# Soft-rope attention: the order of the spare bank's products and the maxima within a part of a step

## The diff under test

In each part TensorE now runs the transposes of the maxima and the spare bank's products ahead of the maxima's products. VectorE takes the bank's result ahead of the maximum.

```diff
         for r, part in places():
             g, v = pair_at(r), pair_at(r - PV_LAG)
+            G_ = group_turned(r, part)
+            if G_ is not None:
+                turn_maxima(G_)
+            through_bank(r, part)
             if g is not None:
                 maxima(g, part)
             now = scores_at(r, part)
             for s, c in now[:-1]:
                 scores(s, c)
-            G_ = group_turned(r, part)
-            if G_ is not None:
-                turn_maxima(G_)
-            through_bank(r, part)
             if v is not None:
                 weighted(v, part)
             for s, c in now[-1:]:
@@ vector
             if part == 2 and v is not None and bank_idle:
                 with_queries(v)
+            from_bank(r, part)
             if g is not None:
                 maximum(g, part)
-            from_bank(r, part)
             if part == 2 and v is not None and not bank_idle:
                 with_queries(v)
```

## The computation

```python
# layer 0: soft-rope attention, 16 heads of 8, 4 nodes per head
q, k, v = (x @ Wq), (x @ Wk), (x @ Wv)            # by heads
node_probs = softmax(x @ Wr)                       # [B, H, S, 4]
expected_pos = cumsum(node_probs, axis=2) - node_probs
pos = clip(expected_pos, 0, 1023)                  # cos and sin interpolated at pos
cos_w = einsum('bhsk,bhskd->bhsd', node_probs, cos); sin_w = the same with sin
q_r = q * cos_w + rotate_half(q) * sin_w; k_r likewise
scores = q_r @ k_r.T * SCALE + log(node_probs @ node_probs.T + 1e-8), causal
out = softmax(scores) @ v @ Wo
x = layernorm(x + out)
# layer 1: two local-attention layers (8 heads of 64, window 64, rotary xpos) with gated FFNs
x = layernorm(x + L0_ffn(x))
```

## Baseline

| | before |
|---|---|
| median of 3 runs | 1272.43 us (1270.94 to 1274.25) |
| profiled execution, own time | 1271.69 us |
| its span | 1269.9 us |
| TensorE busy (share of span) | 1161.6 us (91%) |
| VectorE busy | 913.7 us (72%) |
| ScalarE busy | 678.3 us (53%) |
| GpSimd busy | 553.4 us (44%) |

### Its profile

The page is one execution under the profiler, slowest core; times in us unless marked ns, Lnnn a source line. Parts: engine busy times, 40 slices in busy tenths (PEclk is TensorE's granted clock), DMA queues, the critical chain, the costliest instruction groups (busy, mean ns, idle before and its releaser), DMA issues. The chain is left out here.

```text
span 1269.9 us, 33188 instructions
## 1 busy us (share of the span) xinstructions
PE 1161.6 (91%) x13643; PEld 600.8 (47%) x13643; DVE 913.7 (72%) x1503; ACT 678.3 (53%) x1076; POOL 553.4 (44%) x637
## 2 busy tenths in 40 slices
PE   5467999999999998998999999999999999999987
PEld 3223333333333333335556555655565556555554
DVE  7999797979786666756677667767766686677535
ACT  4325757666665554644455445544554565555443
POOL 2055446363635310456544554454446435544400
PEclk8677999999999999999899999999999999999999
DMA  2532436262524343005101220122022112202210
GB/s 64 122 98 40 100 61 131 41 138 47 118 58 92 92 122 94 18 1 133 49 26 32 56 55 18 40 56 56 13 52 64 40 34 56 56 12 54 56 27 17
DMA packets 60913, 77.51 MB, mean 61 GB/s; under 512 B 9010, under 2 KB 46684, under 8 KB 59740
## 3 DMA queue, kind: packets, MB, share of 16 engines
q1 hardware_dynamic: 59932, 74.61, 24.6%
q10 hardware_dynamic: 832, 0.79, 0.4%
HBM read 40.28 MB, written 19.92 MB: 47 GB/s over the span
## 5 line engine op out<-in xcount | busy, mean ns | idle before, releaser
L1899 POOL TENSOR_TENSOR b_W<-b_W,b_rot 128x512 f32<-128x512 f32 x128 | 160.6, 1274 | 261.4 <-DVE b_rot L1798 261.4
L603 DVE TENSOR_REDUCE a_mN<-ps 128x2 f32<-128x256 f32 (+3 forms) x256 | 202.5, 817 | 52.6 <-PE ps L399 52.2
L761 ACT ACTIVATE a_E<-ps 128x768 f32<-128x768 f32 (+1 forms) x192 | 168.8, 879 | 133.2 <-PE ps L425 130.4
L439 PE MATMUL ps<-a_E,a_v 128*36 128x512 f32 (+3 forms) x1024 | 178.0, 447 | 15.6 <-DVE a_Ot L623 8.7
L1260 PE MATMUL ps<-b_w_qkv,b_hT 128*128 128x512 f32 x384 | 184.7, 612 | 1.1 <-DVE b_v L1735 0.8
L1797 DVE TENSOR_TENSOR b_W<-ps,b_tab 128x512 f32<-128x512 f32 x128 | 87.9, 687 | 111.4 <-ACT b_sq L1556 111.2
L1546 ACT ACTIVATE b_E<-ps 128x512 f32<-128x512 f32 x128 | 69.4, 594 | 153.7 <-PE ps L1227 153.6
L1853 POOL TENSOR_TENSOR b_W<-b_W,b_rn 128x512 f32<-128x512 f32 x128 | 129.9, 1042 | 1.9
L393 PE MATMUL ps<-a_k,a_q 48*64 48x128 bf16 (+3 forms) x1024 | 78.9, 308 | 25.4 <-DMA a_k<-split_rows 15.9
L1260 PEld LDWEIGHTS ps<-b_w_qkv,b_hT 128*128 128x128 f32 x384 | 66.8, 189 | 73.2 <-issue 72.7
L439 PEld LDWEIGHTS ps<-a_E,a_v 128*36 128x36 f32 x1024 | 45.6, 112 | 113.5 <-issue 63.8
(11 more groups left out here) (250 smaller groups left out, 2354.7 us busy)
## 6 DMA issues: line engine op xcount, KB each, us to landing
a_Pq<-kept_probs SPq DMA_DIRECT2D x128, 72.0 KB
b_v_even<-b_v SPq DMA_DIRECT2D x16, 520.0 KB, 5.2
b_v_even<-b_v SPq DMA_DIRECT2D x16, 390.0 KB, 6.4
split_rows<-a_s SPq DMA_DIRECT2D x16, 384.0 KB, 2.8
a_q<-split_rows SPq DMA_DIRECT2D x32, 192.0 KB, 4.6
a_k<-split_rows SPq DMA_DIRECT2D x28, 192.0 KB, 5.4
split_rows<-a_s SPq DMA_DIRECT2D x16, 256.0 KB, 2.1
b_xT<-xs SPq DMA_DIRECT2D x16, 256.0 KB, 3.0
```

The costliest lines, as they stand in the source:

```text
L439: last = pe.matmul(ps[64 * e:64 * e + NODES * AUG, PV, P * j:SEQ], v2[:, j, at:at + NODES * AUG], E[g % 2][:, e, E_OFF[j]:E_OFF[j] + E_COL ...
L603: dve.tensor_reduce(mN[G_ % 2][:, i, 2 * pp:2 * pp + 2], ps[:, first:first + 2, off:off + P * i + P], AX_X, ALU.max).then_inc(S["max_sb"], 1)
L761: act.activation(E[g % 2][:, :, CHUNK_OFF[c]:CHUNK_OFF[c] + n], ps[:, S0:S0 + 2, 0:n], ACT.Exp, scale=SCALE_A).then_inc(S["E_sb"], 1)
L1899: pool.tensor_tensor(w, w, r, ALU.add).then_inc(S["add_sb"], 1)
```

## Forecast, written ahead of the run

The prediction took TensorE to set the end in the soft-rope steps. Score waits fall 3 us, waits before the maxima's products 1 us, about 1 us returns as Ot waits: -3 us of 1272.4, forecast 1269.5 us, range 1264 to 1277.

## On the chip

The edit cost 1.0% of the run time.

The kernel after the change takes 1286.03 us (1284.22 to 1286.54, 4 runs), against 1272.34 us before (4 runs). The ratio is 1.0103, 95% interval 1.009 to 1.0116: 13.7 us slower.

What follows compares the result with a forecast made beforehand.

Steps and rivals of the forecast that it cites:

- What it moves is their readers' start: In parts with a bank product: same products reordered; bank's readers start under 1 us earlier, the maxima's about 1.1 us later.
- The bank's readers start earlier: ScalarE takes the bank ahead of its exponentials, so an earlier bank frees it for the exponential the next scores await.
- 3 us of the waits for the exponentials: TensorE's idle time before the score products (L419), up to 560 us: 3 us of 14.8 us go.
- 1 us of those before the maxima's products: TensorE's waits for VectorE before the maxima's products, up to 560 us: 1 us of 8.9 us goes.
- Waits for Ot grow by 1 us: Before the weighted sums (L439), where Ot is free just in time: about 1 us comes back as Ot waits.
- The way to a slower time: Later maxima on VectorE delay Ot and the maxima's banks; 26 Ot waits growing 0.25 us add 6.5 us; slower: chance 0.2.

Runs made afterwards that it cites:

- run 192: Not a label: "put into the run 192 times" means one 64x64 bf16 product added per group of maxima's products to the kernel before; 1273.55 us, ratio 1.0009.

## Afterwards

### Why the prediction was wrong

It forecast 1269.5 us, with 1264 to 1277 as its range, and the kernel took 1286.0 us. Main cause: the new order of TensorE's products splits a run of 64x64 products that overlapped. In the kernel before, the scores of one part and the maxima of the next stood side by side, and the second started 0.03 us after the first, inside it. The change puts a product over all 128 rows between them, which starts 0.16 us after. From the first weighted sums to the last that happens 95 times more often than before (284 against 189), and 95 x 0.14 us is 13.3 us, by this count nearly all of the 13.7 us lost. The profile counts this time as busy: TensorE's busy time grew by 14.7 us.

Point by point:

- *"TensorE runs the same products in a part ... in the other order. What it moves is their readers' start."* This step failed: the sum has no term for the order itself, which has a price of its own. Added to the kernel before at the head of the maxima's products, in 192 places, a product of 16 columns over the full array cost 22.0 us more than the same one in 64x64 form (1295.5 against 1273.6 us). Made fp32, the 64x64 product cost 6.1 us more, so the shape in the array counts for much more than the data type. In TensorE's busy time of the stage the two come to 42.2 and 13.6 us, since fewer waits took up part of both. The Trainium skill says in "TensorEngine Tiling (Array Packing)", section "Key Properties", that changing the tiling mode drains TensorE. The gap of 0.16 us against 0.03 us agrees. How much of it is draining and how much the weight load of the 128-row product, which starts no earlier than the product itself, these runs don't separate.
- *The bank's readers start earlier, and 3 us of the waits for the exponentials and 1 us of those before the maxima's products go.* The direction was right, the sizes weren't: the first fell by 0.9 us (14.8 to 13.9), the second by 2.8 us (8.9 to 6.1). That the sum, 3.7 us, is near the 4 us forecast is luck. The 2.8 us lie ahead of the first weighted sums, where other waits grew, and the kernel after reaches those only 0.6 us earlier (98.2 against 98.8 us).
- *Waits for Ot grow by 1 us.* Right in direction, too small: 3.8 us (8.7 to 12.5). Ot is what VectorE makes of the finished weighted sums; it frees their bank for the next pair. In the kernel after, ahead of the weighted sums of step 38, VectorE's maximum of 1.23 us starts behind a bank product and the maxima's products, and Ot right behind the maximum. TensorE waits 0.61 us for it (rows below the list), against 0.24 us at the same place before.
- *The way to a slower time: late maxima, at 1279 us.* Its mechanism exists and isn't the main one. With VectorE's order changed alone the kernel took 1277.8 us, 5.5 us more than before, nearly all of it where VectorE waited for a bank product ahead of a maximum that was ready. But the two halves don't add up. With TensorE's order changed alone the kernel took 1314.7 us, so given that order VectorE's new one saves 28.7 us: the single spare bank must be emptied before TensorE comes back to it at the head of the next part. The products of q and k waited 17.6 us for that with TensorE's order alone, and 1.2 us with both.

The maximum, Ot and the weighted sums of step 38 in the kernel after:

```profile
340.15 1.23 DVE L603 TENSOR_REDUCE a_mN<-ps 128x2 f32<-128x1024 f32 x1 [1.40 <-PE ps L399]
341.29 0.68 DVE L623 TENSOR_TENSOR a_Ot<-ps,a_Pq 128x512 f32<-128x512 f32 x1
342.12 0.63 PE L439 MATMUL ps<-a_E,a_v 128*36 128x512 f32 x2 [0.61 <-DVE a_Ot L623]
```

From the first weighted sums to the last, TensorE idles 38.1 us before and 37.9 us after, so the gains and losses in waits cancel. It is busy 418.9 us before and 434.0 us after; with its order alone changed 434.4, with VectorE's alone 418.9. The split run is seen singly in the stretches from one group of weighted sums to the next: 67 of 191 grew by 0.11 to 0.19 us, and in each of them the order holds exactly one more place where a 128-row product follows a small one.

A kernel that keeps the bank product early and the run whole, by moving the weighted sums ahead of the maxima's products, has no more such places than the kernel before, and TensorE is busy 421.2 us in that stage. It took 1303.5 us all the same, since TensorE's waits for Ot rose to 35.1 us. Whether some order has both the early bank and an early Ot stays open; none was tried.

### What to carry to other kernels

On a TensorE that sets the end, read the order of products as a cost: list the shape in the array (rows by columns) of neighbouring groups, and see whether a reordering raises the number of places where small tiles are followed by a full-array product. Here each such place cost 0.14 us, and it shows only in the start-to-start distance of neighbouring groups, never as a wait. When two engines share a single buffer, don't judge a change of both orders by its halves: alone they cost 42.3 (TensorE's) and 5.5 us (VectorE's), and both together 13.7 us.

### What the runs showed of the hardware

- Groups of four products of at most 64x64 in the array overlap across group borders: 0.03 us from start to start, for a group that lasts 0.23 us. The same border with a full-array product behind it takes 0.16 us.
- Coming back from the full array to small products, a 16-column full-array product was followed after 0.11 us, against 0.01 us for the 64x64 one. Behind a long bank product no such difference is seen: from the node values' products to the small ones of the maxima took 1.85 us, and from the same products to the weighted sums over 128 rows 1.85 us too.
- A 64x64 bf16 product of 16 columns put into the run 192 times left the time the same within the noise (ratio 1.0009, interval 0.9997 to 1.0021).
